# A four-layer conditioned transformer on one sequence per core: a shift taken around layer 3's attention, and banks, order and root bounds moved

## What was changed

Seven things are changed. In layer 3, v no longer has its product of the shift with `wv`; a column `v3_col` is made in layer 2's MLP by one product and a copy on VectorE, and its product with `o3` is added to the residual sum ahead of layer 3's projection. In layer 3's norms the sum of squares goes straight to GpSimd's root, and the bound is put on the root in the operation that makes `hT`; a 129th column of 1e-15 is added to the squares. In layer 2's MLP the norm's scale is multiplied into the `up2` weights on GpSimd, and `xa` is a plain copy. In layer 1 the product for `context` goes to bank 7 in place of 6, and the wait for `cnd_ready` goes behind it to the products that need it. In layer 0 the second scores are made in the order of groups 0, 1, 3, 2.

```diff
@@ GpSimd
             def root(which):
-                pool.wait_ge(var_ready, norm_no(which))
-                nc.gpsimd.tensor_tensor(rstd[:, :], base[:, :], minus_half[:, :], ALU.pow).then_inc(rstd_ready, 1)
+                if which[0] == "3":
+                    pool.wait_ge(sum_sq_ready, ("3a", "3m").index(which) + 1)
+                    of = sum_sq
+                else:
+                    pool.wait_ge(var_ready, norm_no(which))
+                    of = base
+                nc.gpsimd.tensor_tensor(rstd[:, :], of[:, :], minus_half[:, :], ALU.pow).then_inc(rstd_ready, 1)
...
+            nc.gpsimd.memset(x_and_tiny[:, D:], TINY).then_inc(tiny_made, 1)
...
+            wait_weights(pool, "up2")
+            pool.wait_ge(max_ready, NR * ATTENTIONS.index(2) + 1)
+            n = NORMS.index("2m")
+            nc.gpsimd.tensor_scalar(w_up2[:, :, :].rearrange("p c d -> p (c d)"), w[:, WCOL["up2"]], mod_a[:, n:n + 1], None, ALU.mult)\
+                .then_inc(w_up2_ready, 1)
@@ ScalarE
-                    nc.scalar.activation(square[:, :], bank(STREAM), ACT.Square, accum_out=sum_sq[:, :]).then_inc(sum_sq_ready, 1)
+                    nc.scalar.activation(square[:, :], bank(STREAM, D + 1), ACT.Square, accum_out=sum_sq[:, :]).then_inc(sum_sq_ready, 1)
@@ VectorE
-            def squares_base(which):
-                dve.wait_ge(sum_sq_ready, ("3a", "3m").index(which) + 1)
-                nc.vector.tensor_scalar(base[:, :], sum_sq[:, :], D * EPS3 * EPS3, None, ALU.max).then_inc(var_ready, 1)
...
-                    nc.vector.tensor_scalar(xa[:, :], tokens, scale, None, ALU.mult).then_inc(xa_ready, 1)
+                    if which == "2m":
+                        nc.vector.tensor_copy(xa[:, :], tokens).then_inc(xa_ready, 1)
+                    else:
+                        nc.vector.tensor_scalar(xa[:, :], tokens, scale, None, ALU.mult).then_inc(xa_ready, 1)
...
-                    nc.vector.tensor_tensor(hT[:, :], roots, xa[:, :], ALU.mult).then_inc(hT_ready, 1)
+                    if which[0] == "3":
+                        nc.vector.scalar_tensor_tensor(hT[:, :], roots, ROOT3_MAX, xa[:, :], ALU.min, ALU.mult).then_inc(hT_ready, 1)
+                    else:
+                        nc.vector.tensor_tensor(hT[:, :], roots, xa[:, :], ALU.mult).then_inc(hT_ready, 1)
...
             modulate("2m")
-            squares_base("3a")
+            dve.wait_ge(v3_col_done, 1)
+            nc.vector.tensor_copy(v3_col[:, :], bank(5, 1)).then_inc(v3_col_ready, 1)
             modulate("3a")
...
             attention(3)
-            squares_base("3m")
             modulate("3m")
@@ TensorE, the residual sum (x is columns 0 to 127 of x_and_tiny)
-                mm(bank(STREAM), ident, x[:, :], stop=False)
+                if (kind, layer) in (("down", 2), ("out", 3)):
+                    pe.wait_ge(tiny_made, 1)
+                    mm(bank(STREAM, D + 1), ident, x_and_tiny[:, :], stop=False)
+                else:
+                    mm(bank(STREAM), ident, x[:, :], stop=False)
@@ TensorE, attention
                     wait_weights(pe, "q3")
+                    pe.wait_ge(v3_col_ready, 1)
...
-                last = mm(bank(6), hT[:, :], wv, start=layer != 2, stop=layer != 3)
+                last = mm(bank(6), hT[:, :], wv, start=layer != 2)
...
-                elif layer == 3:
-                    last = mm(bank(6), shift_b, wv, start=False)
                 last.then_inc(v_done, 1)
...
-                for g in range(NR):
+                for g in (0, 1, 3, 2) if a == 0 else range(NR):
...
+                elif layer == 3:
+                    mm(bank(STREAM), v3_col[:, :].broadcast_to([D, T]), wcol("o3"), start=False, stop=False)
                 pe.wait_ge(att_ready, a + 1)
@@ TensorE, mlp(2)
                     add_x("down", 2)
+                    wait_weights(pe, "v3")
+                    mm(bank(5), wcol("v3"), cnd[:, 7:8].broadcast_to([D, T])).then_inc(v3_col_done, 1)
                 pe.wait_ge(hT_ready, hT_no(f"{layer}m"))
-                wait_weights(pe, f"up{layer}")
+                if layer == 0:
+                    wait_weights(pe, "up0")
+                else:
+                    pe.wait_ge(w_up2_ready, 1)
                 for c in range(FC):
-                    mm(bank(c), wcol(f"up{layer}", c), hT[:, :], start=False).then_inc(up_done, 1)
+                    mm(bank(c), wcol("up0", c) if layer == 0 else w_up2[:, c, :], hT[:, :], start=False).then_inc(up_done, 1)
@@ TensorE, layer 1
             pe.wait_ge(v_lin_ready, 1)
-            pe.wait_ge(cnd_ready, 1)
-            mm(bank(6), exp_k[:, :], v_lin[:, :]).then_inc(lin_done, 1)
+            mm(bank(7), exp_k[:, :], v_lin[:, :]).then_inc(lin_done, 1)
...
             mm(bank(2), vcol("c").broadcast_to([128, T]), ident).then_inc(c_spread, 1)
+            pe.wait_ge(cnd_ready, 1)
             condition(6, 0, "cond2m")
```

More of the change, by code:

```diff
@@ L29 @@
 EPS3 = 1e-6
+ROOT3_MAX = (D * EPS3 * EPS3) ** -0.5
+TINY = 1e-15
 LOADS = [
@@ L105, in build @@
         ident_r = sb("ident_r", [128, 128], F32R)
-        x = sb("x", [T, D])
+        x_and_tiny = sb("x_and_tiny", [T, D + 1])
+        x = x_and_tiny[:, 0:D]
         x_biased = sb("x_biased", [T, D])
@@ L118, in build @@
         late_cols = sb("late_cols", [128, FC])
+        v3_col = sb("v3_col", [128, 1])
         xa = sb("xa", [D, T])
@@ L135, in build @@
         mv = sb("mv", [128, 2])
-        square = sb("square", [128, D])
+        square = sb("square", [128, D + 1])
         sum_sq = sb("sum_sq", [128, 1])
@@ L171, in build @@
         silu = sb("silu", [D, FC, T])
+        w_up2 = sb("w_up2", [D, FC, D])
         psum = ctx.enter_context(nc.psum_tensor("psum", [128, 8, BANK], F32))
@@ L187, in build @@
         half_made, ones_made, ident_r_made = sem("half_made"), sem("ones_made"), sem("ident_r_made")
+        tiny_made = sem("tiny_made")
         v_zeroed, eps_made = sem("v_zeroed"), sem("eps_made")
@@ L196, in build @@
         lin_cols_done, lin_cols_ready = sem("lin_cols_done"), sem("lin_cols_ready")
+        v3_col_done, v3_col_ready = sem("v3_col_done"), sem("v3_col_ready")
         late_cols_done, late_cols_ready = sem("late_cols_done"), sem("late_cols_ready")
@@ L202, in build @@
         x_biased_ready, out_ready, xa_ready = sem("x_biased_ready"), sem("out_ready"), sem("xa_ready")
+        w_up2_ready = sem("w_up2_ready")
         diag_down0_ready, c_spread = sem("diag_down0_ready"), sem("c_spread")
@@ L494, in modulate @@
                     tokens, roots = (bank(b, at=at) for b, at in TURNED[which])
-                    if which != "1a":
+                    if which not in ("1a", "2m"):
                         dve.wait_ge(mod_ready, mod_no(which))
-                    nc.vector.tensor_scalar(xa[:, :], tokens, scale, None, ALU.mult).then_inc(xa_ready, 1)
+                    if which == "2m":
+                        nc.vector.tensor_copy(xa[:, :], tokens).then_inc(xa_ready, 1)
+                    else:
+                        nc.vector.tensor_scalar(xa[:, :], tokens, scale, None, ALU.mult).then_inc(xa_ready, 1)
                     if which in ("2a", "2m"):
@@ L603, in _ @@
             link(nc.vector.reciprocal(k_inv[:, :], bank(0, 1)), (lin_done, 7))
-            nc.vector.scalar_tensor_tensor(context[:, :], bank(6), k_inv[:, :], const_of("blocks"), ALU.mult, ALU.mult)\
+            nc.vector.scalar_tensor_tensor(context[:, :], bank(7), k_inv[:, :], const_of("blocks"), ALU.mult, ALU.mult)\
                 .then_inc(context_ready, 1)
```

## The program it belongs to

```python
# layer 1: linear attention, q softmax over features, k softmax over tokens
ctx = einsum('bnhd,bnhl->bhdl', softmax(k, 1), v); y = einsum('bnhd,bhdl->bnhl', softmax(q, -1), ctx)
# layer 2's MLP: xn is a layer norm times (1 + scale), plus shift
h = gelu(xn @ w1 + b1); x = x + (h @ w2 + b2)
# layer 3
def adaln(x, c):
    shift = silu(c) @ shift_w.T + shift_b
    scale = clip(silu(c) @ scale_w.T + scale_b + 1, 0.1, 10)
    norm = maximum(l2norm(x) * D ** -0.5, 1e-6)
    return x / norm * norm_w * scale + shift
def attention(x):                       # 16 heads of 8
    q, k, v = split(x @ qkv_w.T)
    p = softmax(where(mask == 0, -inf, q @ k.T * 8 ** -0.5))
    return (p @ v) @ proj_w.T + proj_b
x = x + attention(adaln(x, c)); x = x + gated_mlp(adaln(x, c))
```

## Baseline

| | |
|---|---|
| time, median of 3 runs | 61.79 us (61.65 to 61.82) |
| profiled execution, time of its own | 61.74 us |
| its span, slowest core | 60.0 us (the 8 cores 59.1 to 60.0) |
| granted TensorE clock | 0.998 to 1.0 on all cores |
| TensorE matmuls, busy | 56.2 us, 94% of the span |
| VectorE, ScalarE, GpSimd busy | 27.2, 31.7, 8.7 us |
| chain that ended last | PE 89%, DVE 5%, issue 1% |
| layer 0's attention, idle time of PE's weight load before the first `neg_max` product | 0.76 us, to 9.92 us |
| layer 3's attention, the same | 0.76 us, to 47.25 us |
| `neg_max` reductions on VectorE | 12, mean 683 ns |

### Its profile

How to read it: one execution, slowest core, us unless ns; L and a number is a source line. 1 busy time by engine, 2 the same in 40 slices (tenths; PEclk the granted TensorE clock), 3 DMA queues, 4 the chain that set the end, 5 groups by cost and what they waited for, 6 DMA issues and landing times.

```text
span 60.0 us, 1398 instructions; the slowest of 8 cores (59.1 to 60.0 us)
## 1 busy us (share of the span) xinstructions
PE 56.2 (94%) x555; PEld 46.2 (77%) x555; DVE 27.2 (45%) x82; ACT 31.7 (53%) x76; POOL 8.7 (15%) x30
## 2 busy tenths in 40 slices
PE   4999999999999999999999999979999999999940
PEld 1318974998899999899883798959787489799930
DVE  0142489403682654660769910550157960122720
ACT  2693270961869707507824394297656096385400
POOL 3445002300000005566000000000210000042000
PEclk9999999999999999999999999999999999999999
DMA  0668497999998000000000000000000000000001
GB/s 0 107 148 230 97 220 153 282 258 322 307 316 287 22 0 0 11 0 5 0 0 5 0 0 11 0 0 0 0 0 0 0 0 11 0 0 0 0 0 44
DMA packets 2342, 4.25 MB, mean 71 GB/s; under 512 B 416, under 2 KB 1184, under 8 KB 2336
## 3 DMA queue, kind: packets, MB, share of 16 engines
q1 hardware_dynamic: 2160, 4.14, 25.3%
q10 hardware_dynamic: 144, 0.03, 0.3%
q0 software_dynamic: 32, 0.00, 0.0%
HBM read 4.10 MB, written 0.07 MB: 70 GB/s over the span
## 4 chain that ended last, share of the span: by engine, by line
PE 89%; DVE 5%; issue 1%; ACT 0%
PE psum L656 84%; PE psum L678 2%; PE psum L673 1%; DVE k_round L527 1%; DVE xhat L487 1%; PE psum L684 1%; DVE bn L464 1%; DVE xa L497 1%; DVE hT L504 1%; DVE x_out L651 0%; ACT x L387 0%; DVE mv L467 0%
## 5 line engine op out<-in xcount | busy, mean ns | idle before, releaser
L656 PE MATMUL psum<-hT,w 128*128 128x128 f32 x54 | 7.8, 284 | 0.2 <-DVE hT L504 0.2
L656 PEld LDWEIGHTS psum<-ident_r,neg_max 128*128 128x128 f32 x48 | 5.9, 189 | 2.6 <-DVE neg_max L536 1.5
L536 DVE TENSOR_REDUCE neg_max<-psum 128x4 fp32r<-128x512 f32 x12 | 7.5, 683 | 0.7 <-PE psum L656 0.5
L656 PEld LDWEIGHTS psum<-hT,w 128*128 128x128 f32 x54 | 6.7, 191 | 0.8 <-DVE hT L504 0.6
L656 PE MATMUL psum<-ident_r,neg_max 128*128 128x128 f32 x48 | 6.6, 282 | 0.0
L290 POOL TENSOR_TENSOR rstd<-base,minus_half 128x1 f32<-128x1 f32 x4 | 2.2, 559 | 27.0 <-DVE base L475 24.4
L371 ACT ACTIVATE probsT<-psum 128x512 f32<-128x512 f32 x8 | 4.1, 600 | 3.8 <-PE psum L656 3.8
L656 PE MATMUL psum<-const-bfloat16-1.0 128*128 128x512 bf16 x10 | 4.4, 601 | 0.8 <-PEq L1060 0.8
L544 DVE TENSOR_TENSOR att<-psum,inv_sums 128x128 f32<-128x128 f32 x3 | 0.9, 292 | 8.2 <-PE psum L656 5.4
L656 PE MATMUL psum<-probsT,const 128*32 128x128 f32 x96 | 3.8, 276 | 0.0
L656 PE MATMUL psum<-probsT,v_pad 128*32 128x128 f32 x96 | 3.7, 273 | 0.0
(11 more groups left out here) (148 smaller groups left out, 110.5 us busy)
## 6 DMA issues: line engine op xcount, KB each, us to landing
w<-weights SPq DMA_DIRECT2D x3, 512.0 KB, 8.9
w<-weights SPq DMA_DIRECT2D x3, 256.0 KB, 5.2
w<-weights SPq DMA_DIRECT2D x2, 384.0 KB, 8.5
w<-weights SPq DMA_DIRECT2D x1, 320.0 KB, 4.5
w<-weights SPq DMA_DIRECT2D x1, 192.0 KB, 3.7
const<-constants SPq DMA_DIRECT2D x1, 136.0 KB, 2.5
w<-weights SPq DMA_DIRECT2D x1, 128.0 KB, 3.5
const<-constants SPq DMA_DIRECT2D x1, 68.0 KB, 3.5
```

The lines of the kernel that those rows point to most:

```text
L536: nc.vector.tensor_reduce(neg_max[:, g * NI:(g + 1) * NI], bank(g, BANK).rearrange("p (i k) -> p i k", i=NI), AX.X, ALU.max, negate=True). ...
L656: return nc.tensor.matmul(out, lhsT, rhs, start=start, stop=stop)
```

## Measured

Change in run time: -0.82%.

| | before | after |
|---|---|---|
| time, median of 5 runs | 61.79 us (61.65 to 61.94) | 61.26 us (61.15 to 61.45) |
| ratio | | 0.9918, 95% interval 0.9894 to 0.9942 |
| profiled execution, time of its own | 61.74 us | 61.45 us |
| its span, slowest core | 60.0 us (core 7) | 59.6 us (core 0) |
| TensorE matmuls, busy | 56.2 us, 94% | 55.9 us, 94% |

The account below looks back on a forecast made before the run. The prediction took TensorE's order of work as the bound nearly everywhere. Its terms, 0.22 + 0.09 + 0.05 + 0.05 + 0.05 - 0.06, summed to 0.40 us off, giving 61.4 us with a range of 61.0 to 61.85.

Parts of the forecast that it names:

- the product of the shift with `wv`: Layer 3's attention: without this product before the mask product, the scores can start about 0.22 us earlier; 0.22 taken off.
- TensorE's order held the first scores: Layer 3's attention: k_round is done at 45.65, but the mask product starts only then and the scores at 45.96.
- the maxima, the exponentials and the values follow the first scores: Layer 3's attention: these later stages were to move with the earlier scores, within the 0.22 us taken off.
- the two products that replace it are nearly hidden: One runs while TensorE waits for layer 2's hT, the other while it waits for the attention's result.
- the wait for `cnd` holds layer 1's product for `context`: Layer 1: the product waits for cnd, ready at 23.26, though its values are ready sooner; 0.09 us off without it.
- a plain copy into `xa` saves 0.05 in layer 2's MLP: Layer 2's MLP: xa as a copy is about 0.05 us shorter than the scaling of 0.35, and on the path.
- the shorter way to the roots gives at most 0.05: Layer 3's norms: at most 0.05 us off, since fill products hold TensorE about as long as the root does.
- the bound inside `hT`'s operation costs 0.06 in the MLP's norm: Layer 3's MLP: hT with two operations costs 0.35 us, as for context, against 0.29 before; 0.06 on.
- the order 0, 1, 3, 2 in layer 0 gives 0.05: Layer 0's second scores: the new order gives 0.05 us, as the reductions (683 ns each) soon bind again.
- VectorE's steps inside the norms hold the rest of the chain beside TensorE's 89%: Whole kernel: TensorE's order holds 89% of the chain, VectorE's short steps inside the norms the rest.
- The feared other way: Both new products (0.22 each) and layer 3's longer hT (0.12) land on the path, scores stay held: 62.1 us.

## Looking back

### Why the prediction was right

The forecast was 61.4 us, 0.39 below the median before; measured were 61.26, 0.53 below, inside the range of 61.0 to 61.85. By the traces the kernel gained 0.585 us. The main cause, the largest single one, is the product of the shift with `wv`, which stood in TensorE's order between v's own product and the last mask product of layer 3's attention, ahead of the first scores. Without it the way from the start of `k_round` to the first `neg_max` reduction is 1.31 us in place of 1.535, alike on all cores, and with what its replacement costs the part is worth 0.20. The prediction had taken 0.22 for it, from two matmul starts. Three runs bear it out: with the product put back that way was 1.54 us again; with a product that nothing reads in its place it was 1.54 too, so the cost is TensorE's time there (the copy of v, `v_pad`, started 0.89 to 0.91 us behind `k_round`'s start in all of these kernels, the one before too); with the column alone in the kernel before it was 1.31.

- That TensorE's order held the first scores: true. Their loads start 0.30 to 0.31 us behind the mask product in every kernel, whether `k_round` ended with that product's start or 0.22 behind it.
- That the maxima, the exponentials and the values follow the first scores: only in part. The four reductions and the sums came 0.22 us earlier, counted from `k_round`; the first exponential came 0.02 earlier, as the product ahead of it stands behind the second scores, which wait for `q_heads`. TensorE's sums hang on the last maximum, and so the gain held all the same.
- That the two products that replace it are nearly hidden: true. The one in layer 2's MLP cost nothing (`hT` to the next `xa` is 3.42 us before and after), the one ahead of the last projection of the attention cost 0.02 to 0.03 (1.87 us to 1.90).
- That the wait for `cnd` holds layer 1's product for `context`, 0.09: true and worth 0.13. The product's weight load then starts 0.05 us after `v_lin` ends; with the wait it starts 0.12 after `cnd` ends, and `cnd` itself ends 0.07 after `v_lin`. With the wait alone put back, and the other bank kept, `v_lin` to `context` went from 0.87 us to 1.005, so the bank had no part.
- That a plain copy into `xa` saves 0.05 in layer 2's MLP: true, 0.06 (0.35 to 0.29 us for the operation, 0.38 to 0.32 from `xa` to `hT`). The scaling of the weights takes GpSimd 1.58 us beside the reductions of layer 2's attention, and the stretch from `neg_max` to `att` there did not grow (5.165 us before, 5.17 after).
- That the shorter way to the roots gives at most 0.05, as fill products hold TensorE about as long: this step failed in size. It gave 0.11 in the attention's norm and 0.05 in the MLP's, and with VectorE's maximum put back ahead of the root 0.115 and 0.05 were lost again. The fill did hold TensorE's products until about the time of the root, but not its weight load: before, the load came after a wait for the root and stood in the open ahead of its product; after, it runs under the mask product. The Trainium skill, TensorE: Matmul & The Clock Gate, section "Step-by-step: what each phase is for", says that TensorE pulls a weight load ahead of products in flight while the products keep their order. The trace agrees: the load for the root starts at 43.32 and its product at 43.45, with the mask product started at 43.23.
- That the bound inside `hT`'s operation costs 0.06 in the MLP's norm: wrong. It took 0.29 us, as the plain product did. The price of 0.35 had been read from `context`, whose scalar is a column with one value for each partition; here the scalar is a constant. The sum also counted it for one norm, though both norms of layer 3 take the form; at a price of nothing this changed nothing.
- That the order 0, 1, 3, 2 in layer 0 gives 0.05: 0.04. The `neg_max` products start 1.18 us behind the first reduction in place of 1.22. No run tried this part alone, nor the copy into `xa`.
- That VectorE's steps inside the norms hold the rest of the chain beside TensorE's 89%: misread. The profile before gives all of VectorE 5%. The sum does not use it.

So the sum came out at 0.585 where 0.40 was forecast: 0.11 of the difference is the roots, 0.06 the constant, 0.04 the wait, and 0.03 of it went to the product with `o3`. The median of the times lies nearer to the forecast than the traces do, and that nearness is luck. The feared other way, with both new products on the path, didn't come about.

One thing showed how narrow the place was. Put behind the four first scores, where TensorE's weight loads stood idle for 0.24 us, the product of the shift with `wv` made the kernel slower than before (ratio 1.0070, 1.0039 to 1.0102): it delayed the second scores by 0.42 us, and v with them. What each of the two delays would cost by itself was not tried.

### What to carry to other kernels

Where one engine's order of work is the bound, count a small product by the start of what stands behind it, and ask whether a vector operation beside it ends first: a product is free only where the next one would wait anyway. When an operand feeds a matmul as its weights, give it enough lead for the weight load to hide too, not just for the product to find it ready. Test the releaser that a row names by the distances in two kernels: here the loads kept their 0.31 us to the mask product while their distance to the end of the named `k_round` went from 0.31 to 0.09. Take the price of an operation from a row with the same kinds of operands, and compare stages between marks on each core, since two kernels whose times differ by 0.5 us had first-`k_round` starts that differ by up to 0.9 us between the cores of one run.

### What the runs showed of the hardware

- With their input in PSUM and a column of scalars VectorE's 128x128 operations took 0.35 us (`xa`, `context`), with a constant or none 0.29 (`hT` in both forms, the copy). Where the input was in SBUF, an operation with one column took 0.28 to 0.29 (`xhat` in layer 2's MLP).
- Between products on 32-row strips and one on the whole array TensorE's loads stood idle: 0.24 us ahead of the full product placed behind the strip products, though all that it reads had long been there. The Trainium skill, TensorEngine Tiling (Array Packing), section "Key Properties", says that a change of tiling mode drains TensorE. The trace agrees as far as such gaps can: after strip loads at 45.02 the full load came at 45.45, while strip loads followed strip loads by 0.21 where `q_heads` was ready. The other way, strip loads started 0.30 to 0.31 us behind a full mask product, where a full load (that for the root, 43.32) started 0.09 behind one. No run here separates the drain from another reason for loads not to be pulled ahead.
- What waited for `cnd` started 0.12 us after its recorded end: the product's load behind two waits, and GpSimd's first operation on it (23.20) with its one. What waited for `v_lin` or `q_heads` started 0.05 after, the second scores behind three waits. So the number of waits does not explain the difference; what does was not tried.
